# Second layer of a mixture-of-experts kernel: high activations times both weight parts in one 512-column matmul

## What was changed

The high and low parts of the second-layer weights of a chunk lie side by side in one tile. High activations times both parts is one matmul of 512 columns, which leaves its high-weight half in columns 0 to 255 of the bank and its low-weight half in columns 256 to 511; low activations times the high weights are added to the first half. The halves are added on the way out. In shared blocks VectorE adds the bias and then, in a second operation, the other half. In routed blocks ScalarE first copies the low half to `y_low` (at the start of its work on the next block), VectorE adds the two halves, and GpSimd adds the bias in place before the scatter.

```diff
-        pj_hi, pj_lo = [sb("pj_hi_0", [P, HC, D], FP32R)], [sb("pj_lo_0", [P, HC, D], FP32R)]
+        pj_parts = [sb("pj_parts_0", [P, HC, 2, D], FP32R)]
...
+        y_low = sb("y_low", [P, BT, D])
...
+        pj_parts.append(sb("pj_parts_1", [P, HC, 2, D], FP32R))
+        pj_hi, pj_lo = ([w[:, :, a, :] for w in pj_parts] for a in range(2))
...
+            def add_bias(t, par):
+
+                nc.gpsimd.tensor_tensor(y_sb[:, par], y_sb[:, par], b2_now[:, par:par + 1, :].to_broadcast([P, BT, D]), ALU.add).then_inc(biased, 1)
+                pool.wait_ge(biased, t + 1)
+
...
                 pool.wait_ge(y_evac, (t + FIRST) * BT)
+                if t >= 2:
+                    add_bias(t - 2, par)
...
-                        for j, (h, w) in enumerate(((ht_hi, pj_hi), (ht_hi, pj_lo), (ht_lo, pj_hi))):
-                            last = mm(y_bank[i][:, 0:D], h[:, c, i * P:(i + 1) * P], w[slot][:, c, :], start=c == 0 and j == 0, stop=c == HC - 1 and j == 2)
+                        tokens = slice(i * P, (i + 1) * P)
+                        mm(y_bank[i][:, :], ht_hi[:, c, tokens], pj_parts[slot][:, c].rearrange("p a n -> p (a n)"), start=c == 0, stop=False)
+                        last = mm(y_bank[i][:, 0:D], ht_lo[:, c, tokens], pj_hi[slot][:, c, :], start=False, stop=c == HC - 1)
...
+            def low_halves(n):
+
+                for i in range(BT):
+                    act.wait_ge(y_full, n * BT + i + 2)
+
+                    act.wait_ge(y_evac, n * BT + i + 1)
+                    A(y_low[:, i, :], y_bank[i][:, D:2 * D], ACT.Copy).then_inc(y_copied, 1)
+
+            def block_of(n, par, biases, following=None, next_x=True, after_routed=False):
+
+                if after_routed:
+                    low_halves(n - 1)
...
-            def outputs(n, par, i):
+            def outputs(n, par, i, biases=None):
                 dve.wait_ge(y_full, n * BT + i + 2)
-                V.tensor_tensor(y_sb[:, par, i, :], y_bank[i][:, 0:D], b2_now[:, par, :], ALU.add).then_inc(y_evac, 1)
+                if biases is None:
+                    dve.wait_ge(y_copied, (n - FIRST) * BT + i + 1)
+                    V.tensor_tensor(y_sb[:, par, i, :], y_bank[i][:, 0:D], y_low[:, i, :], ALU.add).then_inc(y_evac, 1)
+                    return
+                dve.wait_ge(biases_set, biases)
+                V.tensor_tensor(y_sb[:, par, i, :], y_bank[i][:, 0:D], b2_now[:, par, :], ALU.add).then_inc(y_halves, 1)
+                dve.wait_ge(y_halves, halves(n) + i + 1)
+                V.tensor_tensor(y_sb[:, par, i, :], y_sb[:, par, i, :], y_bank[i][:, D:2 * D], ALU.add).then_inc(y_evac, 1)
```

More of the change, by code:

```diff
@@ L235, in build @@
         y_sb = sb("y_sb", [P, 2, BT, D])
+        y_low = sb("y_low", [P, BT, D])
         b2_now = sb("b2_now", [P, 2, D])
-        pj_hi.append(sb("pj_hi_1", [P, HC, D], FP32R))
-        pj_lo.append(sb("pj_lo_1", [P, HC, D], FP32R))
+        pj_parts.append(sb("pj_parts_1", [P, HC, 2, D], FP32R))
+        pj_hi, pj_lo = ([w[:, :, a, :] for w in pj_parts] for a in range(2))
         table = ExitStack()
@@ L325, in build @@
         biases_set = sem("biases_set")
+        biased = sem("biased")
         h_full = sem("h_full")
@@ L330, in build @@
         y_evac = sem("y_evac")
+        y_halves = sem("y_halves")
+        y_copied = sem("y_copied")
         z_out = [sem("z_out_0"), sem("z_out_1")]
@@ L1040, in hidden @@
                 last.then_inc(h_act, 1)
-            def block_of(n, par, biases, following=None, next_x=True):
+            def low_halves(n):
[6 more added lines that the diff above has]
+                    low_halves(n - 1)
                 if following:
@@ L1072, in _ @@
                 block_of(n, n % 2, None, (1, 1) if n == FIRST - 1 else None)
+            block_of(FIRST, ODD, 3, (0, 2))
             with act.Fori(0, (BLOCKS - 1) // 2) as i:
-                block_of(i * 2 + FIRST, ODD, i * 2 + 3, (0, i + 2))
-                block_of(i * 2 + 1 + FIRST, 1 - ODD, i * 2 + 4, (1, i + 2))
-            block_of(FIRST + BLOCKS - 1, ODD, BLOCKS + 2, (0, (LOADS + 1) // 2))
+                block_of(i * 2 + 1 + FIRST, 1 - ODD, i * 2 + 4, (1, i + 2), after_routed=True)
+                block_of(i * 2 + 2 + FIRST, ODD, i * 2 + 5, (0, i + 3), after_routed=True)
             for n in range(FIRST + BLOCKS, NBLOCKS):
-                block_of(n, n % 2, biases_of(n), None, n < NBLOCKS - 1)
+                block_of(n, n % 2, biases_of(n), None, n < NBLOCKS - 1, n == FIRST + BLOCKS)
         @block.vector
@@ L1326, in hidden, with halves @@
                 V.tensor_tensor(ht_lo[:, pair, :], h_f[:, p], ht_hi[:, pair, :].bitcast(FP32), ALU.subtract).then_inc(h_ready, 1)
-            def outputs(n, par, i):
+            def outputs(n, par, i, biases=None):
                 dve.wait_ge(y_full, n * BT + i + 2)
-                V.tensor_tensor(y_sb[:, par, i, :], y_bank[i][:, 0:D], b2_now[:, par, :], ALU.add).then_inc(y_evac, 1)
+                if biases is None:
[6 more added lines that the diff above has]
+                V.tensor_tensor(y_sb[:, par, i, :], y_sb[:, par, i, :], y_bank[i][:, D:2 * D], ALU.add).then_inc(y_evac, 1)
+            def halves(n):
+                return (n if n < FIRST else n - BLOCKS) * BT
             def add_shared(n, par):
@@ L1366, in block_of @@
                     job_last()
-                dve.wait_ge(biases_set, biases)
-                outputs(n, par, 0)
+                outputs(n, par, 0, biases)
                 if following:
                     fc_low(2, *following)
-                outputs(n, par, 1)
+                outputs(n, par, 1, biases)
             def best(t0, t1):
@@ L1491, in _ @@
             split_x(1)
-            dve.wait_ge(biases_set, biases_of(0))
-            outputs(0, 0, 0)
+            outputs(0, 0, 0, biases_of(0))
             logits_of(GROUPS - 1, M_ALL - 1)
@@ L1496, in _ @@
             choices()
-            outputs(0, 0, 1)
+            outputs(0, 0, 1, biases_of(0))
             places()
@@ L1509, in _ @@
                 count[0], count[1] = t * PAIRS + links, 0
-                block_of(t + FIRST, (t + ODD) % 2, t + 3, (t + 1, 1 - t), (t + 2, t))
+                block_of(t + FIRST, (t + ODD) % 2, None, (t + 1, 1 - t), (t + 2, t))
             with dve.Fori(1, (BLOCKS - 1) // 2) as i:
@@ L1514, in _ @@
                     count[0], count[1] = t * PAIRS + links, 0
-                    block_of(t + FIRST, (par + ODD) % 2, t + 3, (t + 1, 1 - par), (t + 2, par), True, i)
+                    block_of(t + FIRST, (par + ODD) % 2, None, (t + 1, 1 - par), (t + 2, par), True, i)
             count[0], count[1] = (BLOCKS - 1) * PAIRS + links, 0
-            block_of(FIRST + BLOCKS - 1, ODD, BLOCKS + 2, (BLOCKS, 1), (LOADS - 1, 0), True, BLOCKS // 2)
+            block_of(FIRST + BLOCKS - 1, ODD, None, (BLOCKS, 1), (LOADS - 1, 0), True, BLOCKS // 2)
             def combine(j):
```

## The program it belongs to

```python
x = x + tanh(g_xattn) * xattn(layernorm(x), ctx, ctx, mask, ...)
x = x + tanh(g_ffn) * ffn(layernorm(x), ...)
# ffn:
shared = new_gelu(xf @ Wfc_s + bfc_s) @ Wproj_s + bproj_s
for e in range(8):
    h = new_gelu(xf @ Wfc[e] + bfc[e]) @ Wproj[e] + bproj[e]
    routed = routed + h * gate[:, e:e + 1]
return shared + routed
```

## Baseline

| what | value |
|---|---|
| time, median of 3 runs | 606.06 us (605.56 to 606.34) |
| profiled execution: its own time, its span | 607.49 us, 605.7 us |
| TensorE busy | 565.1 us (93%) |
| VectorE busy | 488.8 us (81%) |
| ScalarE busy | 379.3 us (63%) |
| GpSimd busy | 157.3 us (26%) |
| share of the chain that ended last | PE 60%, issue 29%, DVE 8% |

### Profiler output for the unedited kernel

How to read it: one execution, slowest core, us unless ns; L and a number is a source line. 1 busy time by engine, 2 the same in 40 slices (tenths; PEclk the granted TensorE clock), 3 DMA queues, 4 the chain that set the end, 5 groups by cost and what they waited for, 6 DMA issues and landing times.

```text
span 605.7 us, 14079 instructions
## 1 busy us (share of the span) xinstructions
PE 565.1 (93%) x4557; PEld 521.0 (86%) x4557; DVE 488.8 (81%) x1062; ACT 379.3 (63%) x1143; POOL 157.3 (26%) x186
## 2 busy tenths in 40 slices
PE   5979899899998979899999999999999999999994
PEld 4667677677776759899999999999999999999993
DVE  3777767677687687967989989998998998899588
ACT  2578786777787862225667757766776776776230
POOL 2211000000010012002335435444543544442100
PEclk9989999999999998899999999999999999999998
DMA  8561000061001011061577666767757767761462
GB/s 229 177 184 79 19 1 19 5 196 59 0 18 35 3 36 37 18 244 71 169 249 240 196 217 232 228 195 231 244 182 226 242 209 212 220 218 36 132 207 95
DMA packets 68262, 84.95 MB, mean 140 GB/s; under 512 B 10181, under 2 KB 59205, under 8 KB 68101
## 3 DMA queue, kind: packets, MB, share of 16 engines
q1 hardware_dynamic: 63813, 74.30, 37.6%
q0 software_dynamic: 4416, 10.24, 5.8%
HBM read 73.19 MB, written 13.16 MB: 143 GB/s over the span
## 4 chain that ended last, share of the span: by engine, by line
PE 60%; issue 29%; DVE 8%; POOL 1%; DMA 1%; ACT 0%; SPq 0%; POOLq 0%; ACTq 0%; DVEq 0%
PE scores L837 19%; PE products_pv L851 14%; PE turned L851 14%; PE turned L837 6%; PE turned L823 2%; DVE X L1526 1%; DMA w<-in_L_xattn_Wv_dram 1%; DVE ht_lo L1326 1%; DVE pj_lo L1305 1%; POOL kb L567 1%; PE turned L680 1%; PE misc L897 1%; PE misc L648 0%; PE scores L634 0%; DVE negmax L1135 0%
## 5 line engine op out<-in xcount | busy, mean ns | idle before, releaser
L945 ACT ACTIVATE prob<-scores,negmax 128x154 f32<-128x154 f32 x256 | 97.1, 396 | 41.5 <-DVE negmax L1135 41.2
L1038 ACT ACTIVATE h_f<-scores,b_now 128x256 f32<-128x256 f32 x186 | 78.2, 472 | 60.4 <-PE scores L837 40.7
L837 PE MATMUL scores<-rows_turned_hi,fc_hi 128*128 128x256 f32 x372 | 104.0, 279 | 0.0
L837 PE MATMUL scores<-rows_turned_hi,fc_lo 128*128 128x256 f32 x372 | 103.6, 279 | 0.0
L837 PE MATMUL scores<-rows_turned_lo,fc_hi 128*128 128x256 f32 x372 | 103.6, 278 | 0.0
L975 ACT ACTIVATE pj_hi<-raw_pj 128x512 fp32r<-128x512 f32 x100 | 60.2, 628 | 68.9 <-PE turned L851 68.9
L1326 DVE TENSOR_TENSOR ht_lo<-h_f,ht_hi 128x512 fp32r<-128x512 f32 x124 | 85.7, 691 | 3.4
L1135 DVE TENSOR_REDUCE negmax<-scores 128x3 f32<-128x462 f32 (+1 forms) x96 | 55.2, 580 | 31.7 <-PE scores L700 30.8
L851 PE MATMUL products_pv<-pj_hi,ht_hi 128*128 128x256 f32 x248 | 74.5, 300 | 2.6 <-DVE ht_lo L1326 2.5
L592 POOL DMA_INDIRECT rows<-x_rows,src_row x46 | 48.3, 1050 | 89.2 <-issue 47.7
L851 PE MATMUL products_pv<-pj_hi,ht_lo 128*128 128x256 f32 x248 | 71.4, 288 | 0.0
(11 more groups left out here) (189 smaller groups left out, 1494.9 us busy)
## 6 DMA issues: line engine op xcount, KB each, us to landing
raw_pj<-in_L_ffn_Wproj_dram SPq DMA_DIRECT2D x46, 512.0 KB, 4.7
raw_fc<-in_L_ffn_Wfc_dram SPq DMA_DIRECT2D x23, 1024.0 KB, 5.0
v_blocks<-zeros SPq DMA_DIRECT2D x4, 640.0 KB, 7.5
vs<-v_blocks SPq DMA_DIRECT2D x4, 640.0 KB, 4.6
z_of_choice<-z_rows SPq DMA_DIRECT2D x4, 640.0 KB, 8.3
X<-in_x_dram SPq DMA_DIRECT2D x8, 256.0 KB, 5.1
x_rows<-y SPq DMA_DIRECT2D x8, 256.0 KB, 2.2
raw_fc<-in_L_ffn_Wfc_s_dram SPq DMA_DIRECT2D x2, 1024.0 KB, 5.9
```

What stands on the lines that cost most here:

```text
L837: last = mm(h_bank[p][:, c * BN:(c + 1) * BN], w[:, k, hid], xx[:, k, :], start=k == 0 and i == 0, stop=k == KC - 1 and i == 2)
L945: last = A(prob[:, n, h * KV:(h + 1) * KV], s_bank[u % S_BANKS][:, (h - h0) * KV:(h - h0 + 1) * KV], ACT.Exp, bias=negmax[:, par, j, hf, h ...
L1038: last = A(h_f[:, p, c, :], h_bank[p][:, c * BN:(c + 1) * BN], ACT.Gelu_apprx_tanh, bias=b1_now[:, par, 2 * p + c:2 * p + c + 1])
```

## Timing with the edit

Change in run time: +6.1%.

The changed kernel took 642.91 us (642.13 to 643.83, 4 runs) against 605.81 us for the kernel before: ratio 1.0614, 95% interval 1.0595 to 1.0633. It is 37 us slower.

The account below looks back on a forecast made before the run. The prediction took TensorE to bound the expert layers, and VectorE after the last matmul. Its sum was 606.1 - 3.3 (matmuls) + 0.7 (end additions) + 0.8 (early additions) + 0.2 (stalls) = 604.5 us, range 601 to 608.

Parts of the forecast that it names:

- the way to slower: Routed blocks: copy and GpSimd addition push last ht_lo 0.3 us past slack in each of 21, giving 609.5 us; slower 0.24.
- the 1.5 us of second additions: Shared blocks' second VectorE addition per tile: about 0.7 us at the end, about 0.8 us in early blocks.
- The delay by ScalarE's copy: Routed blocks: copying the low half delays VectorE's second output by an estimated 0.45 us.
- a slack of 0.5 us: Routed blocks: last ht_lo ends at 370.60, TensorE wants it at 371.10; the copy's delay nearly uses this up.
- 0.2 us had been allowed: Term added for small stalls over all blocks, the slack being nearly used up: 0.2 us.
- The saving of the wide matmul: Second layer: 496 fewer matmuls in 31 blocks, 6 to 7 ns each, about 3.3 us; at best 11 ns, 5.5 us.
- The two spacings: Second-layer matmuls 118 ns apart for 256 columns, attention's 0.21 us for 462; most excess taken to grow with columns.
- The second additions at the end: After the last matmul VectorE is the chain; a second pair of output additions adds about 0.7 us.
- The 0.8 us for the early blocks: Second additions on VectorE's path in block 0 and before the first routed block: about 0.8 us more.

## Looking back

### Why the prediction was wrong

The prediction was 604.5 us (601 to 608); the time is 642.91 us.

**Main cause.** In each of 23 routed blocks GpSimd now adds the bias to a 128x512 tile in SBUF. This holds up one of VectorE's operations with two SBUF inputs for about 1.1 us: two weight subtractions took 2.38 us where they took 1.29, and each of the 17 additions between 320 and 555 us stands beside one operation of 1.78 to 1.82 us instead of 0.7. VectorE prepares the operands of the second layer, and TensorE waits for them. With this addition alone taken out of the changed kernel the time fell to 608.96 us, which is 34 us of the loss; with an addition of zeros alone put into the kernel before, the time rose from 606.77 to 630.72 us. A GpSimd fill of 1.81 us in the same place, which reads nothing, left the subtractions at 687 ns and the time at 608.58 us. So GpSimd being busy and its later work being pushed back explain no more than 2 us of it. The Trainium skill, "SBUF — State Buffer", section "SBUF: two separate sides", says that VectorE and GpSimd share one pair of ports as an exclusive lock, and that a VectorE operation with two SBUF inputs contends only with a GpSimd operation that reads SBUF. The trace agrees on both: VectorE's subtraction was held up by the addition for about 1.1 us, not at all by the fill.

**The step that failed.** The sum gave the GpSimd addition no term, and no reason for that: as GpSimd was 26% busy and off the chain, work put there counted as free. A hold-up stood only in the way to slower, together with ScalarE's copy, at 0.3 us a block; the 609.5 us given for it also leave out the 1.5 us of second additions that the sum has. Measured, VectorE's four weight subtractions of a block lengthened by 4 x (977 - 688) ns = 1.16 us and its four casts by 4 x (542 - 443) ns = 0.40 us, and the interval between blocks grew from 11.70 to 13.21 us, 1.51 us. The mechanism was named as a possibility, at a fifth of its size.

**The delay by ScalarE's copy** was put at 0.45 us, within a slack of 0.5 us. That size held: the copy of the last tile starts at 370.84 and VectorE's addition of it at 371.25, 0.41 us later. With the copy but without the GpSimd addition the kernel took 608.96 us, without both 607.11 us, so the copy by itself costs 1.9 us; 0.2 us had been allowed. The parts do not add: taking only the copy out of the changed kernel gave 633.87 us, 9 us back, and the GpSimd addition costs 34 us beside the copy, 27 us without it (633.87 against 607.11) and 24 us in the kernel before. A slack that the copy uses up would do this, and the traces fit: in the kernel before with the addition, subtractions and casts of a block lengthened by 4 x (1002 - 688) + 4 x (561 - 443) ns = 1.73 us but the interval by only 1.13 us, while in the changed kernel 1.56 us of lengthening gave 1.51 us. No run measured the slack by itself. The copy in ScalarE's timeline of the changed kernel:

```profile
370.84 0.38 ACT L1060 ACTIVATE y_low<-turned 128x256 f32<-128x256 f32 x1 [2.39 <-PE turned L863]
```

**The saving of the wide matmul** was put at 6 to 7 ns for each of 496 matmuls dropped, 3.3 us. The two spacings that it was taken from do not give that: 118 ns for 256 columns and 0.21 us for 462 leave about 4 ns beside the columns, and the second is known to 0.01 us only. In the trace after, 512 + 256 columns take 0.353 to 0.354 us where three matmuls of 256 took 0.354 to 0.360 us (2.83 to 2.88 us for eight), so 0 to 6 ns. With the wide matmul and the second additions of shared blocks alone, the kernel took 607.11 us, ratio 1.0006 (0.9993 to 1.0019) to the kernel before at 606.77 us; the sum puts these parts at 1.8 us below it. In that kernel's profiled execution the 22 routed intervals were 3.5 us shorter together than before. Before, they alternate between 11.55 and 11.84 us, and in the longer ones both layers run slower (4.24 instead of 4.10 us for 36 matmuls of the first); with the wide matmul each takes 11.53 or 11.54 us. So against the short ones next to nothing was saved, and why the long ones are gone stays open. The shared blocks behind the first took back 1.8 us of it. This execution was the fastest of its ten, at 603.97 us; why the median shows no gain stays open.

**The second additions at the end** were put at 0.7 us and measured 0.9 us: the chain after goes from 630.22 to 631.84 between the first of the four output additions and the next operation, before it took 0.70 us (596.87 to 597.57). The 0.8 us for the early blocks was not measured by itself. From the second tile's output in the first shared block to that in the first routed block the profiled execution took 67.24 us before (237.25 to 304.49) and 70.61 us after (235.00 to 305.61), 3.4 us more; with the wide matmul and the second additions alone it was 1.4 us more. The chain at the end, before and after:

```profile
596.87 0.67 DVE y_sb L1330 x2
597.54 0.03 issue
597.57 0.76 DVE X L1337
```

```profile
630.22 0.34 DVE y_sb L1357
...
630.93 0.43 DVE y_sb L1357
631.36 0.02 issue
631.38 0.43 DVE y_sb L1359
631.81 0.03 issue
631.84 0.76 DVE X L1369
```

### What to carry to other kernels

An elementwise operation moved to an idle GpSimd is not free if it reads SBUF while VectorE runs operations with two SBUF inputs: charge VectorE with its duration (here 1.3 us for 128x512 float32, of which VectorE lost 1.1 us in each block), and ask what waits behind VectorE. Slack is spent once: delays that meet in one block have to be added before they are compared with it. Merging matmuls that keep their column count saves at most what the trace shows beside the columns, here 0 to 6 ns for each matmul dropped.

### What the runs showed of the hardware

The hold-up goes to whichever operation is on VectorE: a subtraction for the first-layer weights (`fc_lo`) took 1.83 us instead of 0.68 us in one block of the changed kernel without the ScalarE copy, where it started together with GpSimd's addition. GpSimd pays as well: its addition took 1.29 us there, and 1.67 and 1.83 us in two blocks of the changed kernel where VectorE's operation ended first.

Casts of 128x512, which have one SBUF input, ran at 0.60 to 0.63 us in the block of the changed kernel where GpSimd's indirect DMA instructions ran beside them, and at 0.41 us before that (mean 542 ns after, 443 before). Such an instruction beside it does not make a cast that long by itself: in the kernel before, a cast at 368.16 took 0.48 us while one ran from 367.18 to 368.39. Nor is it needed: in the kernel before with the GpSimd fill, a cast at 379.80 took 0.62 us where GpSimd's copy of the biases ran until 380.14. The Trainium skill, "SBUF — State Buffer", section "Who interferes with whom", says that VectorE casts can run in a mode that takes both ports and contend with GpSimd then; the longer casts agree with it, but no run here took the indirect DMA or the copy away.
